# First attention stage: a single-pass maximum with queries on partitions, then split scores with keys on partitions, and no transposes

### What does this kernel compute?

```python
x = x + _L0_xattn_ref(ctx_1024, _layernorm(x), ln1_w, ln1_b, ln2_w, ln2_b, Wq, Wkv, Wo)
x = x + _L0_ffn_ref(_layernorm(x), ...)          # top-2 adapters
x = x + _L1_xattn_ref(_layernorm(x), ctx_1024, ctx_1024, mask, ...)
x = x + _L1_ffn_ref(_layernorm(x), ...)          # top-2 of 8 experts

def _L0_xattn_ref(x, latents, ...):
    xn, latn = _layernorm(x, ln1_w, ln1_b), _layernorm(latents, ln2_w, ln2_b)
    q = latn @ Wq
    k, v = jnp.split(jnp.concatenate([xn, latn], axis=1) @ Wkv, 2, axis=-1)
    q, k, v = heads(q), heads(k), heads(v)
    weight = softmax(einsum('bhld,bhnd->bhln', q * scale, k * scale))   # 512 x 666 a head
    return merge(einsum('bhln,bhnd->bhld', weight, v)) @ Wo
```

### What was edited?

All 666 keys of a unit are now taken with keys on partitions, in six blocks `kt` (five of 128, one of 26), each against all 512 queries, so that the exponentials leave ScalarE already laid out for the weighted sum. The maximum has to be known by query before that. So each unit first gets a single product of the rounded parts with queries on partitions (`mx_scores`, eight blocks of two heads by 334 keys), VectorE reduces each (`take_max`) and joins the halves; two small products turn the negated maximum into rows (`rows`), and a fourth product of ones and these rows adds it to the three-part scores. The maximum of a unit is taken during the unit before it. GpSimd adds the blocks of probabilities, a product with ones sums over partitions (`den`), VectorE inverts the sums, and GpSimd scales the result of the heads. The transposes, their copies and the scaling of the probabilities are gone. The layer norm's apply step and the context's transposes of batches 1 to 3 are moved from the start into the stage, and the late buffers no longer share memory with transposed probabilities.

```diff
--- before.py
+++ after.py
...
-        prob = sb("prob", [P, 3, 2, KV0])
-        prob_tail = sb("prob_tail", [P, 3, DH0])
-        nmax = sb("nmax", [P, 3, 2])
-        den = sb("den", [P, 3, 2])
-        rdn = sb("rdn", [P, 3, 2])
-        pT = sb("pT", [P, 2, 2 * KT + 1, S])
+        v0 = sb("v0", [P, 2, NK, P])
+        ones = sb("ones", [P, DH0])
+        ones_r = sb("ones_r", [P, P], F32R)
+        mx = sb("mx", [P, QT, 2, 2])
+        rmax = sb("rmax", [P, 2, S], F32R)
...
+        SC, MXB, PVB, M0, M1 = 0, 3, 5, 6, 7
+
+        rounds = [("q", 0, 0), ("k", 0, 0), ("k", 0, 1), ("q", 1, 0), ("k", 1, 0), ("rows", 0, 0), ("k", 1, 1),
+                  ("v", 0, 0), ("vt", 0, 0)]
+        for u in range(UNITS0):
+            rounds += [("den", u - 1, 0)] if u > 0 else []
+            rounds += [("v", u + 1, 0), ("vt", u + 1, 0)] if u + 1 < UNITS0 else []
+            rounds += [("q", u + 2, 0), ("k", u + 2, 0)] if u + 2 < UNITS0 else []
+            rounds += [("rows", u + 1, 0)] if u + 1 < UNITS0 else []
+            rounds += [("k", u + 2, 1)] if u + 2 < UNITS0 else []
+            rounds += [side_of(u)] if side_of(u) is not None else []
+        rounds += [("den", UNITS0 - 1, 0)]
+        bank_of = {"q": M1, "k": M0, "v": M1, "vt": M0, "rows": M1, "den": M0, "wo": M1, "xt": M1, "ct": M1}
+        number, before, tenant = {}, {}, {}
+        for n, r in enumerate(rounds):
+            number[r], before[r] = n + 1, tenant.get(bank_of[r[0]])
+            tenant[bank_of[r[0]]] = r
...
+                elif kind == "rows":
+                    pe.wait_ge(s["mx_done"], w + 1)
+                    for t in range(QT):
+                        last = mm(ps[:, bank, t * P:(t + 1) * P], nmax1[:, t, :], identb[:], start=True, stop=True)
+                elif kind == "den":
+                    pe.wait_ge(s["sum_step"], SUMS * (w + 1))
+                    for h in range(2):
+                        last = mm(ps[DH0 * h:DH0 * h + DH0, bank, :], ones[:], psums[:, w % 2, h, :], start=True, stop=True)
...
-            def scores(t):
-
-                u, n = divmod(t, QT)
-                if n == 0:
+                        last = tr(ps[:, bank, t * P:(t + 1) * P], xn[:, QT * w + t, :], ident)
+                last.then_inc(s["round_done"], 1)
+
+            def mx_scores(w, j):
+
+                n, c = divmod(j, 2)
+                bank = SC if w == 0 and j % 2 else MXB
+                if j == 0:
+                    pe.wait_ge(s["hi_done"], 3 * w + 3)
+                if w > 0:
+                    pe.wait_ge(s["mx_taken"], MX * w + j)
+                elif j > 1:
+                    pe.wait_ge(s["mx_taken"], j - 1)
+                for h in range(2):
+                    r = slice(DH0 * h, DH0 * h + DH0)
+                    k0 = c * (KV0 - KC)
+                    last = mm(ps[:, bank + h, 0:KC], qh[r, w % 3, n * P:(n + 1) * P], kh[r, w % 3, k0:k0 + KC],
+                              start=True, stop=True)
+                last.then_inc(s["mx_scores"], 1)
+
+            def scores(u, kt):
+
+                n = min(P, KV0 - kt * P)
+                k, banks = slice(kt * P, kt * P + n), [SC + (2 * kt + h) % 3 for h in range(2)]
+                if kt == 0:
                     pe.wait_ge(s["q_lo"], u + 1)
                     pe.wait_ge(s["k_lo"], 2 * u + 2)
-                if t == 0:
-                    pe.wait_ge(s["ct_dve"], B)
-                    pe.wait_ge(s["ct_act"], B)
-                q = slice(n * P, (n + 1) * P)
+                if u + kt == 0:
+                    pe.wait_ge(s["mx_taken"], MX)
                 for i, (qs, ks) in enumerate(((qh, kh), (ql, kh), (qh, kl))):
-                    for c in range(2):
-                        for h in range(2):
-                            if t > 0 and i == 0 and c == 0:
-                                pe.wait_ge(s["e_done"], 2 * t - 1 + h)
-                            r = slice(DH0 * h, DH0 * h + DH0)
-                            last = mm(ps[:, 2 * h + c, 0:KC], qs[r, u % 2, q], ks[r, u % 2, c * KO:c * KO + KC],
-                                      start=(i == 0), stop=(i == 2))
-                            if i == 2 and c == 1:
-                                last.then_inc(s["s_done"], 1)
-
-            def turn_four(t, h):
-
-                pe.wait_ge(s["n_done"], 4 * t + h + 1)
-                if h == 0 and t > 0:
-                    pe.wait_ge(s["ev2"], t)
-                if h == 1 and t > 0:
-                    pe.wait_ge(s["ev1"], t)
-                for k in range(QT):
-                    last = tr(ps[:, T0 + h, k * P:(k + 1) * P], prob[:, t % 3, h, k * P:(k + 1) * P], ident)
-                last.then_inc(s["t1_done" if h else "t0_done"], 1)
-
-            def turn_rest(t):
-
-                pe.wait_ge(s["ev0"], t + 1)
-                pe.wait_ge(s["n_done"], 4 * t + 4)
+                    for h in range(2):
+                        j = PROBS * u + 2 * kt + h
+                        if i == 0 and j >= 3:
+                            pe.wait_ge(s["probs"], j - 2)
+                        r = slice(DH0 * h, DH0 * h + DH0)
+                        mm(ps[0:n, banks[h], :], ks[r, u % 3, k], qs[r, u % 3, :], start=(i == 0), stop=False)
+                if kt == 0:
+                    pe.wait_ge(s["row_copied"], u + 1)
                 for h in range(2):
-                    tr(ps[:, T0, h * P:(h + 1) * P], prob[:, t % 3, h, QT * P:TAIL], ident)
-                tr(ps[0:DH0, T0, 2 * P:3 * P], prob_tail[:, t % 3, :], ident).then_inc(s["t2_done"], 1)
-
-            def pv(u, part):
-
-                if part == 0:
-                    pe.wait_ge(s["ev0"], QT * u + QT)
-                    pe.wait_ge(s["ev1"], QT * u + QT)
+                    r = slice(DH0 * h, DH0 * h + DH0)
+                    mm(ps[0:n, banks[h], :], ones_r[r, 0:n], rmax[r, u % 2, :],
+                       start=False, stop=True).then_inc(s["scores"], 1)
+
+            def pv(u, kt):
+
+                n = min(P, KV0 - kt * P)
+                if kt == 0:
                     pe.wait_ge(s["v_act"], u + 1)
                     pe.wait_ge(s["v_dve"], u + 1)
                     if u > 0:
-                        pe.wait_ge(s["o_done"], u)
-                if part == 2:
-                    pe.wait_ge(s["ev2"], QT * u + QT)
-                for k in ((0, 1), (2,), (3, 4), (5,))[part]:
-                    for h in range(2):
-                        i = QT * h + k if k < QT else (2 * QT + h if k == QT else 2 * KT)
-                        last = mm(ps[DH0 * h:DH0 * h + DH0, PVB, :], v0[:, u % 3, k, DH0 * h:DH0 * h + DH0],
-                                  pT[:, u % 2, i, :], start=(k == 0), stop=(k == KT))
-                if part == 3:
+                        pe.wait_ge(s["pv_taken"], u)
+                    else:
+                        pe.wait_ge(s["ct_taken"], 1)
+                pe.wait_ge(s["probs"], PROBS * u + 2 * kt + 2)
+                for h in range(2):
+                    last = mm(ps[DH0 * h:DH0 * h + DH0, PVB, :], v0[0:n, u % 2, kt, DH0 * h:DH0 * h + DH0],
+                              prob[0:n, h, kt, :], start=(kt == 0), stop=(kt == NK - 1))
+                if kt == NK - 1:
                     last.then_inc(s["pv_done"], 1)
+
+            def unit(u):
+
+                w, z = u + 1, u + 2
+                more, most = w < UNITS0, z < UNITS0
+                if more:
+                    mx_scores(w, 0)
+                scores(u, 1)
+                if more:
+                    mx_scores(w, 1)
+                pv(u, 0)
+                if u > 0:
+                    bank_round("den", u - 1, 0)
+                if more:
+                    bank_round("v", w, 0)
+                    mx_scores(w, 2)
+                scores(u, 2)
+                if more:
+                    mx_scores(w, 3)
+                pv(u, 1)
+                if more:
+                    bank_round("vt", w, 0)
+                    mx_scores(w, 4)
+                scores(u, 3)
+                if more:
+                    mx_scores(w, 5)
+                pv(u, 2)
+                if most:
+                    bank_round("q", z, 0)
+                if more:
+                    mx_scores(w, 6)
+                scores(u, 4)
+                if more:
+                    mx_scores(w, 7)
+                pv(u, 3)
+                if most:
+                    bank_round("k", z, 0)
+                scores(u, 5)
+                pv(u, 4)
+                if more:
+                    bank_round("rows", w, 0)
+                if most:
+                    bank_round("k", z, 1)
+                pv(u, 5)
+                if side_of(u) is not None:
+                    bank_round(*side_of(u))
+                if more:
+                    scores(w, 0)
...
-            def exps(t, h):
-
-                act.wait_ge(s["m_done"], 2 * t + h + 1)
-                if t > 2 and h == 0:
-                    act.wait_ge(s["t2_done"], t - 2)
```

(273 more changed lines are left out.)

197 lines of the change are left out of this document (90 added, 107 removed).

### What did one profiled run look like?

The page is one execution under the profiler, slowest core; times in us unless marked ns, Lnnn a source line. Parts: engine busy times, 40 slices in busy tenths (PEclk is TensorE's granted clock), DMA queues, the critical chain, the costliest instruction groups (busy, mean ns, idle before and its releaser), DMA issues.

```text
span 1246.7 us, 19741 instructions
## 1 busy us (share of the span) xinstructions
PE 1132.7 (91%) x7184; PEld 763.0 (61%) x7184; DVE 685.7 (55%) x1467; ACT 584.3 (47%) x1200; POOL 654.7 (53%) x645
## 2 busy tenths in 40 slices
PE   1789899999999999999999987887999879999998
PEld 0665565676656676565675654554444458888887
DVE  6355455555555555555555554655777774444444
ACT  0455556555555655556555552324655532222222
POOL 2488988878888878888778882013132300000000
PEclk9899999999999999999999998758999969999999
DMA  5000000000000000000000000200000000000001
GB/s 142 1 2 1 1 1 1 2 1 1 1 1 1 1 1 1 1 1 1 1 1 1 1 2 15 65 0 1 1 0 0 0 1 18 18 17 17 17 18 34
DMA packets 18815, 12.21 MB, mean 10 GB/s; under 512 B 3649, under 2 KB 17841, under 8 KB 18737
## 3 DMA queue, kind: packets, MB, share of 16 engines
q1 hardware_dynamic: 15617, 9.58, 2.8%
q10 hardware_dynamic: 3120, 1.57, 0.5%
HBM read 10.10 MB, written 1.05 MB: 9 GB/s over the span
## 4 chain that ended last, share of the span: by engine, by line
PE 65%; POOL 20%; DVE 10%; issue 3%; ACT 1%; DMA 1%; SPq 0%; DVEq 0%; ACTq 0%; POOLq 0%
POOL prob L1411 18%; PE ps L453 9%; PE ps L478 8%; PE ps L747 7%; PE ps L440 6%; PE ps L739 4%; PE ps L741 3%; PE ps L740 3%; DVE pT L1124 3%; PE ps L374 2%; PE ps L375 2%; PE ps L373 2%; PE ps L461 2%; PE ps L417 2%; PE ps L610 2%
## 5 line engine op out<-in xcount | busy, mean ns | idle before, releaser
L1411 POOL TENSOR_SCALAR prob<-prob,rdn 128x640 f32<-128x640 f32 x256 | 480.6, 1889 | 151.8 <-DVE rdn L1116 151.8
L1111 DVE TENSOR_REDUCE nmax<-ps 128x1 f32<-128x666 f32 x256 | 206.1, 847 | 120.9 <-PE ps L440 120.9
L453 PEld LDWEIGHTS ps<-consts,prob 128*128 128x128 f32 x1024 | 109.2, 142 | 173.2 <-POOL prob L1411 98.2
L808 ACT ACTIVATE prob<-ps,nmax 128x666 f32<-128x666 f32 x256 | 206.4, 812 | 3.5 <-DVE nmax L1111 3.5
L453 PE MATMUL ps<-consts,prob 128*128 128x128 f32 x1024 | 159.3, 286 | 51.4 <-POOL prob L1411 44.9
L1124 DVE COPY pT<-ps 128x512 f32<-128x512 f32 x128 | 88.6, 692 | 206.0 <-PE ps L453 206.0
L478 PE MATMUL ps<-pT,v 128*64 128x512 f32 x768 | 194.4, 614 | 0.8 <-DVE big L1131 0.8
L440 PE MATMUL ps<-qk 64*128 64x334 f32 x1536 | 155.1, 334 | 0.7 <-ACT prob L808 0.7
L440 PEld LDWEIGHTS ps<-qk 64*128 64x128 f32 x1536 | 119.5, 189 | 28.2 <-issue 24.2
L824 ACT COPY pT<-ps 128x384 f32<-128x384 f32 x128 | 61.2, 478 | 146.1 <-PE ps L462 146.1
L1470 POOL CAST qk<-pT 128x704 fp32r<-128x704 f32 x8 | 6.2, 769 | 193.8 <-DMA pT<-in_L_ffn_w_dram 168.4
(11 more groups left out here) (197 smaller groups left out, 1793.3 us busy)
## 6 DMA issues: line engine op xcount, KB each, us to landing
pT<-in_L_ffn_w_dram SPq DMA_DIRECT2D x8, 176.0 KB, 2.4
pT<-in_L_ffn_v_dram SPq DMA_DIRECT2D x8, 176.0 KB, 2.4
big<-in_L_xattn_Wkv_dram ACTq DMA_DIRECT2D x2, 512.0 KB, 9.5
pT<-in_L_ffn_w_dram SPq DMA_DIRECT2D x16, 64.0 KB, 2.3
out_dram<-big SPq DMA_DIRECT2D x4, 256.0 KB, 2.3
x<-in_x_dram SPq DMA_DIRECT2D x1, 768.0 KB, 9.6
big<-in_L_xattn_Wq_dram ACTq DMA_DIRECT2D x1, 512.0 KB, 5.7
wo<-in_L_xattn_Wo_dram SPq DMA_DIRECT2D x1, 512.0 KB
```

Of the source, the lines that this page charges most:

```text
L453: last = tr(ps[:, T0 + h, k * P:(k + 1) * P], prob[:, t % 3, h, k * P:(k + 1) * P], ident)
L808: af(prob[:, t % 3, h, :].rearrange("p (c k) -> p c k", c=2), scores_view(h), ACT.Exp, bias=nmax[:, t % 3, h:h + 1], accum_out=den[:, t % ...
L1111: rd(nmax[:, t % 3, h:h + 1], scores_view(h), AX.XY, ALU.max, negate=True).then_inc(s["m_done"], 1)
L1411: g.tensor_scalar(p, p, rdn[:, t % 3, h:h + 1], None, ALU.mult).then_inc(s["n_done"], 1)
```

### What were the times without the change?

| | |
|---|---|
| Time, median of 3 | 1251.61 us (1249.25 to 1255.19) |
| Profiled execution, its own time | 1248.52 us |
| Its span in the trace | 1246.7 us |
| TensorE products busy | 1132.7 us (91%), 7184 instructions |
| TensorE weight loads busy | 763.0 us (61%) |
| VectorE busy | 685.7 us (55%) |
| ScalarE busy | 584.3 us (47%) |
| GpSimd busy | 654.7 us (53%) |
| Chain that ended last | PE 65%, POOL 20%, DVE 10%, issue 3% |

### Faster or slower?

Change in run time: +0.67%.

The changed kernel takes 1259.13 us (median of 8 runs, 1256.69 to 1261.76), the kernel before 1250.36 us (8 runs). The ratio is 1.0067, with a 95% interval of 1.0051 to 1.0083: slower by 8.8 us, where 1215 us had been forecast.

What follows compares the result with a forecast made beforehand. TensorE was taken to bound the first attention stage; per unit 9.1 - 9.3 - 1.4 + 0.6 = -1.0 us, 32 us in all, plus a few for a lighter start against the longer tail, gave 1215 us, range 1165 to 1250.

Steps and rivals of the forecast that it cites:

- That TensorE bounds the stage: First attention stage: TensorE 92% busy in a 100 us stretch, so the price is what it issues per unit plus waits.
- The load of the other engines: Per unit of the first attention: VectorE about 14 us, GpSimd about 13 us, neither full.
- the price of what was added to TensorE beside the maximum: Per unit on TensorE: 24 pairs of 512 columns 6.3 us, denominators 1.0 us, maximum rows 0.3 us.
- Transposes, old score steps, the wait for GpSimd: Removed per unit: 44 transposes and four score blocks, 9.3 us together, and TensorE's 1.4 us wait for GpSimd's normalisation.
- 0.9 us "besides": Credit per unit for other losses of the old schedule, taken off 1.5 us of new waits, net 0.6 us.
- Score blocks with keys on partitions: Added per unit on TensorE: 24 pairs of 512 columns at 0.25 to 0.27 us, scaled up from a row, 6.3 us.
- Denominators and maximum rows: Added per unit on TensorE: denominators as one more pair like the weighted sum's, 1.0 us; maximum rows, 0.3 us.
- "stay as they are": Projections and weighted sum on TensorE would stay unchanged.
- Maximum products: Added per unit on TensorE: 16 single-pass products of 334 columns, 1.5 us.
- The waits for the reductions: TensorE, two banks for maximum products: stops of 0.2 to 1.1 us four times a unit, about 1.5 us.
- The edges: Start and end of the stage: a few us added for a lighter start, the longer tail held against it.
- The strongest way to the other side: VectorE's in-order queue lags TensorE; each of eight maximum blocks costs 0.5 us, 4 us a unit, near 1290 us; slower 0.14.

### Why was the prediction wrong?

**The main cause.** The new layout wins less on TensorE than was forecast, and the exact maximum, which costs about what was forecast, eats all of it. Without the maximum pass the kernel takes 1161.07 us, and an ordinary unit of the first attention 18.9 us instead of the 21.5 us before the change: 2.6 us a unit are won by the new layout, where the forecast's terms had 4.0 us. The single-pass products for the maximum put back 1.1 us a unit (1192.62 us with them and no reductions), and VectorE's reductions with TensorE's waits for them 1.8 us (1259.13 us): 21.75 us, a quarter of a microsecond more than before. The largest single piece of this, 0.9 us a unit, is no work at all. It is a place in VectorE's queue: the seventh reduction of a unit stands behind the low part of the next queries, which waits for a copy on ScalarE. With these two exchanged and nothing else, the kernel took 1234.93 us, 1.3% faster than before (ratio 0.9872, 0.9849 to 0.9895). So the sign of the outcome hung on that order.

**That TensorE bounds the stage** held. In an ordinary unit of 21.75 us it is busy for 20.4 us, VectorE and GpSimd for 13.8 us each (forecast: about 14 and 13). The load of the other engines was read rightly; what was missed is when they serve.

**The step that failed is the price of what was added to TensorE beside the maximum.** The forecast summed one unit's terms to -1.0 us. The table sets them beside the traces, each kind of product taken from its start to the start of what follows, as the mean of ordinary units. The first row is measured in the kernel before (21.5 us a unit) and the next three in the kernel with the maximum pass left out (18.9 us). The maximum products are what the unit gains when they are put back (20.0 us), and the reductions what it gains with these too (21.75 us).

| Term, us a unit | Forecast | Measured |
|---|---|---|
| Transposes, old score steps, the wait for GpSimd, and 0.9 us "besides", all gone | -11.6 | -11.5 |
| Score blocks with keys on partitions | +6.3 | +7.4 |
| Denominators and maximum rows | +1.3 | +1.2 |
| Weighted sum and projections ("stay as they are") | 0 | +0.3 |
| Maximum products | +1.5 | +1.1 |
| Reductions and TensorE's waits for them | +1.5 | +1.8 |
| Sum | -1.0 | +0.25 |

The score blocks, 24 pairs of products of 512 columns, were scaled up from a row and taken to follow one another without a stop. Of the 1.1 us that they missed by, 0.9 us is an overlap that was put at nothing. Between two units two score blocks stand one behind the other, there are three banks for them, and the second block stops until ScalarE has taken the exponentials of the first. It takes 2.02 us to the next kind of work, where such a block elsewhere takes 1.11 us (TensorE, maximum pass left out; L449 and L454 are the score block, L469 the weighted sum):

```profile
162.86 0.39 PE L449 MATMUL ps<-qk 64*128 64x512 f32 x1
163.77 0.96 PE L449 MATMUL ps<-qk 64*128 64x512 f32 x5 [0.51 <-ACT late L841]
164.34 0.61 PE L454 MATMUL ps<-rmax,ones_r 64*128 64x512 f32 x2
164.88 1.08 PE L469 MATMUL ps<-late,v 128*64 128x512 f32 x4
...
168.24 0.96 PE L449 MATMUL ps<-qk 64*128 64x512 f32 x6
169.03 0.39 PE L454 MATMUL ps<-rmax,ones_r 64*128 64x512 f32 x2
169.35 1.08 PE L469 MATMUL ps<-late,v 128*64 128x512 f32 x4
```

In the changed kernel the same stop is listed 26 times between 100 and 700 us, with 9.5 us in all. No run took it away, so this part is read from traces and not shown by an experiment. Over 32 units the whole miss of 1.25 us is 40 of the 44 us by which the forecast was off.

**The waits for the reductions** were seen rightly in kind: the forecast named four places with 0.2 to 1.1 us each, about 1.5 us. TensorE stops at three of them, and with the reductions left out a unit was 1.8 us shorter. But the forecast took off 0.9 us for "what the old schedule lost besides". No row showed such a loss. The trace bears the size out all the same: the transposes took 5.7 us a unit and not 4.8 us, partly in the tail of each block that stood before a wait, and the listed wait was 1.25 us and not 1.4 us. That the credit came out within 0.1 us was luck.

**The edges** were set against each other in the forecast, a lighter start against a longer tail, with a few microseconds left over. They are larger than that and nearly cancel. Up to the start of the last output products the kernel is 13.0 us longer (782.1 us against 769.1 us), and the starts of the 32 copies of the weighted sum divide it:

| Part | Before, us | After, us | Difference |
|---|---|---|---|
| Up to the first score block | 40.7 | 38.9 | -1.8 |
| Units 1 to 30, copy to copy | 668.9 | 691.3 | +22.4 |
| First and last unit | 58.7 | 42.2 | -16.4 |
| Last copy to last output products | 0.75 | 9.6 | +8.9 |

In the 30 middle units, 7.5 us are the quarter microsecond of each. Most of the rest comes of work between units. The layer norm's apply step of batches 1 to 3 was moved from the start to between two reductions; two of the units that hold it are 4.1 and 3.7 us longer. Put back to the start, with its cost there, the kernel takes 1251.03 us, 8.1 us less. In the stage the six scalings of a batch take 3.1 us instead of 1.6 us, TensorE waits 3.0 us, and its granted clock then is at the lower level, 1.2 GHz, for part of the next 4 us. The output products of an earlier batch add 2.0 us to each of four units a batch, while the kernel before lengthened two units by 4.0 us in all for the same. TensorE is on 16 of them for 1.9 us in either kernel. Before, they filled time in which it else waited for GpSimd (1.2 us of listed waits in an ordinary unit, 0.2 us or none in these two), and that time is no longer there; no run tested this. Unit 1 is another such case, which took 5.7 us more than an ordinary one: the masks of the second attention stand on VectorE in front of a reduction, and TensorE waits 3.46 us. The kernel before lost as much at its start (8.3 us over units 1 to 4, against 7.7 us over units 1 and 2 now), so this hardly adds to the difference. The gain in the first and last unit was forecast nowhere. Before, the weighted sum of a unit ran beside the scores of the next, and the last one stood alone for 7.2 us; now the last unit, with nothing left to prepare, takes 7.1 us less than an ordinary one. The tail is the denominators' product, a copy, four reciprocals of 0.94 us and a scaling on GpSimd, one after the other. With the last unit's reciprocals and scaling left out the kernel took 6.1 us less. That a lighter start and a longer tail would cancel thus came true by luck, out of terms that mostly weren't seen.

**The strongest way to the other side** that the forecast named was that VectorE takes its work strictly in turn and lags behind TensorE. That is what happened, but its price was too high: 4 us a unit and 1290 us, where reductions and waits cost 1.8 us. Slower had been given 0.14; one walk through VectorE's list with the start times of TensorE's blocks beside it would have found the low part ahead of the seventh reduction.

On the slow scalings, the Trainium skill, page "SBUF — State Buffer", section "SBUF: two separate sides", says that VectorE and GpSimd hold one port pair by an exclusive lock, so that the loser is blocked for the whole of the other's instruction, for VectorE's two-port modes and, against a GpSimd instruction that reads SBUF, for its operations with two SBUF inputs. The trace agrees: the scalings, median 0.341 us, reach 1.330 us while GpSimd adds at 1.275 us each. The joining of the maxima, 8 values a partition from two SBUF inputs, took 0.195 us before GpSimd had begun its additions, and 1.094 us at the median over all units. VectorE's reductions, which read PSUM, kept their 0.849 us against 0.847 us before. By that page the layout that moves the sums to GpSimd taxes VectorE's operations of these two kinds; in this case only the apply step was shown to be on the path.

### What carries over to other kernels?

When a chain of transposes is replaced by computing a reduction ahead, price the ahead-pass as work plus the round trip of its buffers: with two PSUM banks every block waits for the reduction of the last, and one operation in that engine's queue that itself waits for a third engine is paid in full. Put reductions that free a bank in front of anything that waits. Price a new block from the start of its first product to the start of the next kind of work, and ask of every two blocks in a row whether the banks of the first are free by then. Take a credit for old idle time only from a row. Work moved from the start into a full pipeline isn't hidden by being small, and a chain at the end of the last unit has nothing beside it: here its reciprocals and scaling alone cost 6.1 us.

### What did the runs show of the hardware?

- A pair of row-tiled products of 512 columns starts 0.23 us after the last, against 0.187 us at 334 columns: 53% more columns cost 23% more time, so a single pair was cheaper than scaled up.
- The change from one kind of product to the next isn't free. Six score products take 0.70 us from their start to that of the row product when a maximum product stands before them, and 0.80 us when a weighted sum or a projection does (blocks of 128 keys). A block of two maximum products takes mostly 0.25 to 0.35 us from its start to that of the next block, but the eight together are worth only 1.1 us a unit (the time with them against that without), 0.14 us a block.
- Each of the four waits of 3.0 to 3.5 us on TensorE in the stage was followed by a granted clock at the lower level of 1.2 GHz. After the one of 3.0 us that ends at 240.5 us the clock was 0.67 over 240 to 244 us (1.00 before it), and four products of the weighted sum took 1.46 us to the next start instead of 1.01 us. The waits of up to 1 us in the other units left it at 1.00 (104 to 235, 248 to 426 and 436 to 700 us).
